# Narrow attention products that write three copies of their columns

### What is the reference?

```python
scores = einsum('bnhd,bmhd->bhnm', q, k) * scale      # 77 keys
attn = softmax(where(mask, neg, scores), axis=-1)
out = einsum('bhnm,bmhd->bnhd', attn, v)              # hd 16 in layers 2 and 3
```

### What was edited?

The products of layers 2 and 3 read their columns three times, through a dimension of step zero, and write three copies, 160 columns apart in the same bank. Each instruction has 102 or 153 columns in place of 34 or 51. VectorE still reads the first copy. Number and order of instructions, waits and weights are the same; layers 0 and 1 are untouched.

```diff
+COPIES, WCOPY = 3, 160
...
                         w = a.hd + 1
-                        last = mm(o[:, TFIRST[j] * w:(TLAST[j] + 1) * w], pt,
-                                  vtab[a.name][0:TROWS[j], b, g, TSLOT[j]:TSLOT[j + 1], :],
-                                  start=j == 0, stop=j == TILES - 1, skip_group_check=True)
+                        dst = o[:, TFIRST[j] * w:(TLAST[j] + 1) * w]
+                        src = vtab[a.name][0:TROWS[j], b, g, TSLOT[j]:TSLOT[j + 1], :]
+                        if a is not L0:
+                            dst = o[:, 0:COPIES * WCOPY].rearrange("p (k n) -> p k n", k=COPIES)[:, :, TFIRST[j] * w:(TLAST[j] + 1) * w]
+                            src = src.rearrange("p s d -> p (s d)").unsqueeze(1).to_broadcast([TROWS[j], COPIES, (TLAST[j] + 1 - TFIRST[j]) * w])
+                        last = mm(dst, pt, src, start=j == 0, stop=j == TILES - 1, skip_group_check=True)
                 last.then_inc(done["mix"], 1)
```

### What did one profiled run look like?

The page is one execution under the profiler, slowest core; times in us unless marked ns, Lnnn a source line. Parts: engine busy times, 40 slices in busy tenths (PEclk is TensorE's granted clock), DMA queues, the critical chain, the costliest instruction groups (busy, mean ns, idle before and its releaser), DMA issues.

```text
span 1506.6 us, 22935 instructions
## 1 busy us (share of the span) xinstructions
PE 1396.0 (93%) x8763; PEld 1155.5 (77%) x8763; DVE 927.1 (62%) x2208; ACT 674.0 (45%) x1491; POOL 559.8 (37%) x700
## 2 busy tenths in 40 slices
PE   6999889799899999999998998989999999899999
PEld 5888778577778777777877886768876877688678
DVE  4877663567645757575666465674665466846762
ACT  3666565124445343544544433346432543444344
POOL 4455430016513452354335311372154214720651
PEclk9999999899999999999998999999995999999989
DMA  5143310200000000000000001000000000000000
GB/s 136 33 106 119 123 64 12 62 4 1 1 15 14 2 8 7 15 1 15 1 15 1 15 2 22 1 1 15 14 1 1 15 15 1 1 15 15 1 1 15
DMA packets 46730, 34.10 MB, mean 23 GB/s; under 512 B 21980, under 2 KB 45339, under 8 KB 46107
## 3 DMA queue, kind: packets, MB, share of 16 engines
q1 hardware_dynamic: 46571, 32.59, 7.5%
q10 hardware_dynamic: 48, 0.01, 0.0%
HBM read 23.26 MB, written 8.39 MB: 21 GB/s over the span
## 4 chain that ended last, share of the span: by engine, by line
PE 74%; DVE 11%; POOL 5%; ACT 5%; issue 2%; DMA 2%; SPq 1%; ACTq 0%; DVEq 0%
PE ps L831 9%; PE ps L828 9%; PE ps L788 7%; PE ps L807 7%; PE ps L873 7%; PE ps L884 7%; PE ps L798 6%; PE ps L758 5%; PE ps L841 5%; PE ps L743 4%; DVE mx L1286 2%; POOL pr L1548 2%; PE ps L978 2%; POOL pr L1534 1%; ACT pr L1099 1%
## 5 line engine op out<-in xcount | busy, mean ns | idle before, releaser
L1509 POOL TENSOR_TENSOR rstd<-mv,halfneg 128x1 f32<-128x1 f32 x192 | 107.5, 562 | 437.9 <-DVE mv L1252 437.0
L1099 ACT ACTIVATE pr<-pr 128x616 f32<-128x616 f32 x224 | 159.7, 716 | 184.3 <-POOL pr L1548 96.2
L1548 POOL TENSOR_TENSOR pr<-mx,pr 128x616 f32<-128x616 f32 x128 | 156.0, 1220 | 230.3 <-DVE mx L1286 229.8
L1103 ACT ACTIVATE pr<-ps 128x512 f32<-128x512 f32 x224 | 133.1, 596 | 190.4 <-PE ps L807 190.2
L807 PE MATMUL ps<-ident,pr 128*128 128x128 f32 (+1 forms) x1120 | 170.8, 288 | 23.7 <-POOL pr L1534 9.3
L807 PEld LDWEIGHTS ps<-ident,pr 128*128 128x128 f32 (+1 forms) x1120 | 130.5, 145 | 63.3 <-POOL pr L1534 17.6
L831 PEld LDWEIGHTS ps<-vtab,pr 128*128 128x128 f32 (+1 forms) x1280 | 160.2, 198 | 23.8 <-ACT pr L1103 19.7
L1350 DVE TENSOR_TENSOR xt<-xt,ps 128x256 f32<-128x256 f32 x192 | 79.7, 416 | 156.7 <-PE ps L841 65.4
L831 PE MATMUL ps<-vtab,pr 128*128 128x34 f32 (+2 forms) x1280 | 163.0, 279 | 9.1 <-ACT pr L1103 5.6
L828 PE MATMUL ps<-vwo,pr 128*128 128x256 f32 (+1 forms) x640 | 152.0, 386 | 3.1 <-ACT pr L1103 2.5
L788 PE MATMUL ps<-wk,tt 128*128 128x308 f32 x512 | 148.3, 433 | 2.3 <-ACT tt L1078 1.7
(11 more groups left out here) (201 smaller groups left out, 2437.2 us busy)
## 6 DMA issues: line engine op xcount, KB each, us to landing
out_dram<-xt SPq DMA_DIRECT2D x64, 128.0 KB, 1.7
xt<-in_x_dram SPq DMA_DIRECT2D x32, 128.0 KB, 2.6
xt<-out_dram SPq DMA_DIRECT2D x32, 128.0 KB, 2.1
fc<-in_L_xattn_fc_w_dram SPq DMA_DIRECT2D x2, 1024.0 KB, 5.9
wk<-in_L_xattn_wkv_dram SPq DMA_DIRECT2D x1, 2048.0 KB, 10.6
front<-in_L_xattn_wkv_dram SPq DMA_DIRECT2D x1, 2048.0 KB, 7.8
wo<-in_L_xattn_wo_dram SPq DMA_DIRECT2D x1, 1024.0 KB, 5.7
kb<-in_L_xattn_wq_dram SPq DMA_DIRECT2D x1, 1024.0 KB, 6.4
```

The lines of the kernel that those rows point to most:

```text
L1099: ac(v, v, ACT.Exp, scale=-ATTN[key[0]].scale).then_inc(done["expo"], 1)
L1103: ac(pr[:, run.lane, 0:4 * P], bank(run.lane, 0), ACT.Copy).then_inc(done["pturn_main"], 1)
L1509: p.tensor_tensor(rstd[:, n:n + 1], mv[:, n, 1:2], halfneg[:, :], ALU.pow).then_inc(done["rstd"], 1)
L1548: p.tensor_tensor(p8, mx[:, run.lane, :].unsqueeze(2).to_broadcast([P, HG, KEYS]), p8, ALU.subtract).then_inc(done["below"], 1)
```

### How fast was the old version?

| What | Value |
|---|---|
| median time | 1491.28 us |
| the profiled execution's own time, and its span | 1508.27 us, 1506.6 us |
| TensorE matmul (PE) busy | 1396.0 us, 93% |
| TensorE weight load (PEld) busy | 1155.5 us, 77% |
| VectorE, ScalarE, GpSimd busy | 62%, 45%, 37% |
| chain that ended last | PE 74%, DVE 11%, POOL 5%, ACT 5% |
| granted TensorE clock, mean of the span | 0.960 |

### What did the forecast say?

TensorE was taken to bound the second phase, where the change acts. From 1491 us, 11 us of added pitch and 22 us of regained clock gave 1491 + 11 - 22 = 1480 us, range 1464 to 1503.

### What happened to the run time?

Run time stayed within half a per cent, down by 0.41%.

The kernel with three copies took 1488.03 us (median of 20 runs, 1484.3 to 1491.31), the kernel before in the same comparison 1493.97 us (20 runs, 1486.61 to 1506.29). The ratio is 0.9959, 95% interval 0.9942 to 0.9976: about 6 us faster. The profiled execution took 1487.61 us. The profiled execution of the kernel before (1508.27 us) was a slow one, above every run of this comparison, so the two profiles differ by more than the medians do.

The account below looks back on a forecast made before the run.

Parts of the forecast that it names:

- the clock drops come from the narrow products: Second phase: narrow mixes leave the array streaming a quarter to two fifths of the time; fuller streaming returns most lost clock.
- The prediction's rival: Second phase: TensorE's idle gaps lower the clock, nothing returns, 11 us stay, time 1502 us; no chance of its own given.
- 22 us of lost clock time regained: Gain term, second phase: of about 25 us clock time lost in timed runs, 22 us come back and shorten the time.
- The subtraction behind the 22: Second phase: 39.5 us lost in the profiled run, timed runs some 17 us shorter, so probably about 25 us lost.
- The cost: Narrow products of the second phase: 512 of 1280 instructions take 22 ns more each, adding 11 us.
- pitch of 107 ns: Time per narrow product, set by the weight load; 102 columns (86 ns) stay hidden, 153 columns raise it to about 129 ns.
- The price of 22 ns an instruction for 153 columns: Two narrow products in five, 512 of 1280 instructions, each take 22 ns more.
- go nearly straight into the time: TensorE bounds the second phase, so changes in its pitch and granted clock pass almost fully into the kernel's time.

### Why was the prediction right in its mechanism and wrong in its size?

**The main cause.** Wider products keep TensorE's clock at its full level through nearly all of the second phase, and the wider products' own pitch takes part of that gain back; 6 us (0.41%) remain. What the clock gives: with two copies in place of three, which costs hardly any pitch, the kernel took 1483.19 us at a median clock of 0.9845, beside 1497.37 us at 0.970 of the kernel before, 12 us less by the ratio of 0.9918 and 14 by the medians. What the pitch takes: with three copies of the 51-column products alone it took 1490.70 us at 0.985, 7.5 us more than with two copies at almost the same clock. For the change itself, the line through 18 runs of the kernel before (time = 1466.0 + 0.71 x clock time lost, which is (1 - clock) x time) puts the two at about 16 us given back and 10 to 11 us paid. In the profiled executions the mean granted clock rose from 0.960 to 0.989, that is from 0.040 x 1506.6 = 60 us of clock time lost to 0.011 x 1485.9 = 16 us. That it is the width, and not another rhythm, was run: with one more narrow product in each mix, and no copies, the median clock was 0.962 and the time 1530.67 us.

**Right: the clock drops come from the narrow products and go away.** The prediction's rival, that idle gaps of TensorE and not its narrow products lower the clock, fits one drop of the second phase, which is still there after the change; the others went. The prediction counted 22 us of lost clock time regained in an ordinary run. By the line, a run of 1493.97 us loses (1493.97 - 1466.0) / 0.71 = 39 us, and the change's runs lose 0.011 x 1488 = 16.4: about 23 us regained. That the two agree is partly luck. The subtraction behind the 22 (39.5 us less 17) gives 22.5 and not the "about 25" it was rounded to. And 23 holds for the median of twenty runs, 1493.97 us; the median of three that the prediction had, 1491.28 us, gives 19 by the same line. The Trainium skill, "TensorE: Matmul & The Clock Gate", section "Part 1: The HAM clock gate", says that a gate gives the array one of two clocks, 1.2 or 2.4 GHz, according to how busy TensorE has lately been. The traces here agree on the two clocks: windows of 1 us about the longest slow stretch before, 1129 to 1167 us, stand at 1.00 or at 0.50, with values between only where the clock changes within one. That the clock follows how busy TensorE has been does not show in its recorded busy time: it was busy 10.37 of 12 us in a window at 0.50 before, and 8.95 of 12 us in a window at 1.00 after.

**The cost: right in its sum, in part by luck.** The prediction said that a weight load beside each narrow product sets its pitch of 107 ns, that 102 columns still fit under it, and that 153 columns do not, for 11 us. At equal clock the change costs 10 to 11 us. With every product 102 columns wide the cost was 2 us, and with only the 51-column products tripled 9 us. The price of 22 ns an instruction for 153 columns was right: with only these tripled, two mixes took 0.18 us longer on TensorE, which is 22 ns for each of eight instructions. But 102 columns are not quite free, about 4 us over 128 mixes, so the change occupies TensorE for some 16 us more by the timeline, not 11. Of these only 10 to 11 us come out in the time, as some of it falls where the end doesn't wait for TensorE. The 4 us left out and the pitch that doesn't go straight into the time cancel. That the weight load is what sets the 107 ns fits the widths (34, 51, 68 and 102 columns have nearly one pitch) but was not isolated: no run changed the loads. The Trainium skill, same page, section "LDWEIGHTS (loading the stationary operand)", gives the weight load's time as its columns over 1.2 ns, whatever the rows; for 128 columns that is an estimate of 107 ns. The pitch in the trace agrees: twenty instructions of the narrow products took 2.32 us, less one of 0.279 us, over 19, or 107 ns. One load by itself is recorded for longer, 198 ns in the mean, but the loads overlap in the record: 1280 of them cover 160.2 us, 125 ns each:

```profile
L831 PEld LDWEIGHTS ps<-vtab,pr 128*128 128x128 f32 (+1 forms) x1280 | 160.2, 198 | 23.8 <-ACT pr L1103 19.7
```

**Wrong: that pitch and clock "go nearly straight into the time".** This was the step that failed. For the pitch, 16 us on TensorE became 10 to 11 us of time, which the 4 us left out made good. For the clock nothing made it good: the gain was priced at one microsecond for each microsecond of clock time lost, and over 18 runs of the kernel before it was 0.71. The error came in twice. The timed runs were 17 us shorter than the profiled one, so the prediction took 17 us off the loss; at 0.71 that is 24 us. And the regained 22 us were entered in full, where the line makes 16 us of them: this term of the sum was mis-sized. Done again with 0.71 from the median it had, 1491.28 us: the loss is (1491.28 - 1466.0) / 0.71 = 35.6 us, of which 16.4 stay, so 19 come back, worth 14 us; 1491.28 - 14 + 11 is 1488 us, and 1488.03 was measured. This is no test of the line, since the slope, the 16.4 and the 11 come from the runs. The two profiled executions agree too, though neither is in the line: 60 - 16 = 44 us less lost, times 0.71, less 11, is 20 us, and the spans differ by 1506.6 - 1485.9 = 20.7 us.

Where the missing 0.29 goes can be read from the traces. TensorE runs the same 8763 instructions in both kernels, so the longest slow stretch before can be matched with the same work after. It runs from the first of these two groups to the second, before and then after:

```profile
1129.93 1.40 PE L798 MATMUL ps<-kb,big 64*128 64x308 f32 x4
...
1165.95 1.61 PE L831 MATMUL ps<-vtab,pr 128*128 128x34 f32 x10
```

```profile
1124.95 0.79 PE L800 MATMUL ps<-kb,big 64*128 64x308 f32 x4 [0.28 <-DVE zt L1336]
...
1148.41 1.35 PE L838 MATMUL ps<-vtab,pr 128*128 128x102 f32 x10
```

The windows between these starts, before and after (busy us of PE, PEld, DVE, ACT, POOL, then PEclk, DMA share, GB/s):

```profile
1129.93:1165.95 36.02, 32.54 (x120) 24.32 (x119) 18.32 (x46) 9.40 (x20) 16.89 (x22) 0.50 0.00 1
```

```profile
1124.95:1148.41 23.46, 18.51 (x119) 13.69 (x120) 18.04 (x47) 9.40 (x20) 16.72 (x22) 1.00 0.00 1
```

At half clock this work loses 0.50 x 36.02 = 18.0 us of clock time, and at full clock it is 12.6 us shorter: 0.70 of the loss. The other 5.4 us have three parts. TensorE idles 3.5 us of the slow stretch, and half of that, 1.7 us, is counted as lost although TensorE had nothing to run. At full clock it idles 5.0 us, 1.5 us more, as the other engines' work (VectorE 18.3 and 18.0 us, GpSimd 16.9 and 16.7 us) takes as long as before. And its own busy time falls from 32.54 to 18.51 us and not to half, 16.27: 2.2 us, of which the wider products of three mixes explain 0.4. The whole profile says nearly the same for two copies: its span is 1479.0 us at a clock of 0.986, so 27.6 us less for 60 - 21 = 39 us less lost, or 0.7. How large the three parts are in the other slow stretches was not measured.

### What carries over to other kernels?

In this kernel the lost clock time was a ceiling for what a faster TensorE clock gave. Where the same kernel's runs differ in clock, plot time against clock first, and price the gain by that slope (here 0.71), not by one. Here, columns that only keep the array streaming were nearly free up to the pitch of 107 ns and were paid for beyond it: with two copies the kernel came within 1 us of the line of the kernel before, with three 10 to 11 us above it. Look at the narrowest and the widest product of a group separately, since two in five carried most of this cost.

### What did the runs show that was not expected?

- TensorE's recorded busy share doesn't tell its granted clock: it was busy 10.37 of 12 us in a window at 0.50 before, and 8.95 of 12 us in a window at 1.00 after.

```profile
1140.00:1152.00 12.00, 10.37 (x37) 7.67 (x36) 4.92 (x14) 3.16 (x7) 4.85 (x8) 0.50 0.01 1
```

```profile
1128.00:1140.00 12.00, 8.95 (x57) 6.87 (x56) 8.33 (x24) 5.17 (x11) 9.07 (x12) 1.00 0.00 1
```

- The change narrows the spread: runs of the kernel before went from 1486.61 to 1506.29 us in the 20-run comparison, those of the change from 1484.3 to 1491.31 us. Most of the kernel before's scatter goes with its clock: over 18 runs time and clock time lost correlate at 0.97.
